# Message-passing kernel: the bucket places' prefix product as one fp32 product of summed one-hots, issued at the front of TensorE's group

## What was changed

`prefix` and `totals` become one fp32 matmul each. Their right side is no longer `hot[:, :, j]` but `tile_hot`, the sum of `hot` over j (128x98, fp32), which VectorE makes with one tensor_reduce in `rank_hots`. `lower` is kept in fp32, and `upper` gives way to the fp32 matrix it was cast from. VectorE's wait for the totals of the group before stands now ahead of the sum instead of ahead of `hot`. On TensorE `prefix` moves from behind `filters` to ahead of `rows`, and so in front of the group's work. On VectorE `degrees` moves from the end of the stage to the place between `rank_hots` and `rest`.

```diff
+    tile_hot = m.spare[:, 0:NBK]
-    lower = work[:, 11416:11480].bitcast(BF16)
-    upper = work[:, 11480:11544].bitcast(BF16)
+    lower = work[:, 11416:11544]
...
             def prefix(g):
-                pe.wait_ge(hot_done, ready(g, 0))
-                for j in range(J):
-                    mm = pe.matmul(ps_rank, lower, hot[:, :, j], start=False, stop=False, skip_group_check=True)
-                mm.then_inc(prefix_made, 1)
+                pe.wait_ge(hots_added, ready(g, 0))
+                pe.matmul(ps_rank, lower, tile_hot, start=False, stop=False, skip_group_check=True).then_inc(prefix_made, 1)
...
             def totals(g):
                 pe.wait_ge(rank_mul, ready(g, 0))
-                for j in range(J):
-                    mm = pe.matmul(ps_rank, upper, hot[:, :, j], start=False, stop=False, skip_group_check=True)
-                mm.then_inc(total_made, 1)
+                pe.matmul(ps_rank, m.below[:, :], tile_hot, start=False, stop=False, skip_group_check=True).then_inc(total_made, 1)
...
                 if here:
+                    prefix(here[0])
                     rows(*here)
                     filters(*here[:2])
-                    prefix(here[0])
                     degrees(*here[:2])
                     totals(here[0])
...
-            nc.vector.tensor_copy(upper, m.below[:, :]).then_inc(tables_put, 1)
...
             def rank_hots(g):
-                dve.wait_ge(total_made, free(g))
                 nc.vector.tensor_tensor(hot, digit, m.hi16[:, bass.ds(g * J, J)].unsqueeze(1).to_broadcast([P, NBK, J]),
                                         ALU.is_equal).then_inc(hot_done, 1)
+                dve.wait_ge(hot_done, ready(g, 0))
+                dve.wait_ge(total_made, free(g))
+                nc.vector.tensor_reduce(tile_hot, hot, AX.X, ALU.add).then_inc(hots_added, 1)
...
                 if before:
+                    degrees(before[0])
                     rest(*before[:2])
                 if here:
                     ranks(*here[:2])
                 if before:
                     low(*before[:2])
                     places(*before[:2])
-                    degrees(before[0])
```

More of the change, by code:

```diff
@@ L872, in filter_stages @@
             sem("rank_hots"), sem("prefix_made"), sem("rank_products"), sem("rank_done"), sem("total_made"))
+        hots_added = sem("rank_hots_added")
         deg_turned, deg_added, gidx_done, pool_turn = (
@@ L1088, in pe_windows @@
             pe.matmul(ps_rank, m.zeros[0:1, 0:P], m.zeros[0:1, 0:NBK], start=True, stop=False, skip_group_check=True)
-            pe.wait_ge(tables_put, 5)
+            pe.wait_ge(tables_put, 4)
             staged(pe, G, stage)
@@ L1294, in dve_windows @@
             dve.sem_inc(nodes_hot, 3)
-            dve.wait_ge(tables_put, 5)
+            dve.wait_ge(tables_put, 4)
             def message(g, s):
@@ L1356, in dve_windows @@
             nc.vector.tensor_copy(node_of, m.iota_w[:, :].unsqueeze(2).to_broadcast([P, P, BT])).then_inc(tables_put, 1)
-            dve.wait_ge(tables_put, 6)
+            dve.wait_ge(tables_put, 5)
             def hot_nodes(b, t, i):
```

## The program it belongs to

```python
h = x @ w_in + b_in
Wij = (ssp(f_ij @ w_f1 + b_f1) @ w_f2 + b_f2) * rcut_ij[:, None]     # ssp: softplus - log 2
agg = segment_sum(h[idx_j] * Wij, idx_i, num_segments=n_atoms)       # idx_i = src, idx_j = dst
out = ssp(agg @ w_o1 + b_o1) @ w_o2 + b_o2
x = layernorm(x + out)
# second layer: xw[src] * dinv[src] * dinv[dst], summed over dst, batch norm, relu; layernorm(x + ...)
```

## Baseline

| | |
|---|---|
| median of 3 runs | 8874.29 us |
| profiled execution: its own time, its span | 8886.3 us, 8883.8 us |
| filter groups in the span, by L1310's first and last start | 298.1 to 5780.3 us |
| busy share of the span: PE, DVE, ACT, POOL | 76%, 55%, 40%, 57% |
| busy in 1000 to 5000 us: PE, DVE, ACT, POOL | 2949, 1965, 1776, 2264 us of 4000 |
| granted TensorE clock in 1000 to 5000 us | 0.63 |
| DMA share in 1000 to 5000 us | 0.15, 43 GB/s |

### Profiler output for the unedited kernel

How to read it: one execution, slowest core, us unless ns; L and a number is a source line. 1 busy time by engine, 2 the same in 40 slices (tenths; PEclk the granted TensorE clock), 3 DMA queues, 4 the chain that set the end, 5 groups by cost and what they waited for, 6 DMA issues and landing times. The chain is left out here.

```text
span 8883.8 us, 157817 instructions
## 1 busy us (share of the span) xinstructions
PE 6782.4 (76%) x46628; PEld 4650.2 (52%) x46628; DVE 4878.9 (55%) x12797; ACT 3580.7 (40%) x5657; POOL 5052.7 (57%) x5275
## 2 busy tenths in 40 slices
PE   6677777777777777777777777766669999999995
PEld 5444544454445445444544454456546666666662
DVE  5444444444444444444444444445567777777775
ACT  2344444444444444444444444400343333333334
POOL 4455555555555555555555555532347777777771
PEclk5566666666666666666666666679879999999996
DMA  5211111111111111111111111179542222222222
GB/s 200 70 43 42 44 43 42 43 44 43 42 43 44 43 42 43 44 43 42 44 43 42 43 44 43 41 297 358 197 143 78 76 77 76 77 77 77 77 76 75
DMA packets 434860, 679.54 MB, mean 76 GB/s; under 512 B 221377, under 2 KB 321649, under 8 KB 421329
## 3 DMA queue, kind: packets, MB, share of 16 engines
q0 software_dynamic: 188976, 349.98, 13.2%
q1 hardware_dynamic: 233152, 305.98, 10.8%
q10 hardware_dynamic: 12496, 21.46, 0.7%
HBM read 441.52 MB, written 235.50 MB: 76 GB/s over the span
## 5 line engine op out<-in xcount | busy, mean ns | idle before, releaser
L1478 POOL DMA_INDIRECT msg_tab<-big x3224 | 3113.4, 966 | 2408.8 <-DVE big L1328 1464.6
L2011 POOL DMA_INDIRECT big<-y_parts,big x1616 | 1580.9, 978 | 551.2 <-issue 493.7
L1310 DVE TENSOR_TENSOR big<-big,ps 128x784 f32<-128x784 bf16 x403 | 391.5, 972 | 2390.9 <-PE ps L1057 2390.9
L1062 PE MATMUL ps<-ident,big 128*1 128x128 f32 x806 | 235.7, 395 | 1442.4 <-DVE arena L1334 1442.4
L2092 ACT CAST big<-ps 128x980 bf16<-128x980 f32 x804 | 784.0, 975 | 1268.1 <-PE ps L2040 1268.1
L2052 PE MATMUL ps<-big 128*128 128x384 bf16 x6566 | 1198.0, 326 | 0.0
L2144 DVE TENSOR_SCALAR big<-big,dstF 128x343 bf16<-128x343 f16 (+2 forms) x3216 | 984.8, 339 | 232.7 <-PE ps L2040 138.0
L1209 ACT COPY big<-ps 128x256 f32<-128x256 f32 x403 | 149.9, 372 | 2161.4 <-PE ps L1017 2161.4
L1031 PEld LDWEIGHTS ps<-big 128*128 128x128 f32 x3224 | 717.2, 327 | 337.4 <-ACT big L1209 337.4
L1062 PEld LDWEIGHTS ps<-ident,big 128*1 128x1 f32 x806 | 34.5, 81 | 1606.7 <-DVE arena L1334 1606.4
L1031 PE MATMUL ps<-big 128*128 128x128 f32 x3224 | 835.8, 441 | 0.5 <-ACT big L1209 0.5
(11 more groups left out here) (277 smaller groups left out, 11244.7 us busy)
## 6 DMA issues: line engine op xcount, KB each, us to landing
arena<-msg_tab SPq DMA_DIRECT2D x98, 1746.0 KB, 8.5
big<-in_edge_attr SPq DMA_DIRECT2D x403, 128.0 KB
msg_tab<-big POOLq DMA_INDIRECT x3224
msg_tab<-big POOLq DMA_DIRECT2D x103, 291.0 KB
big<-y_parts,big POOLq DMA_INDIRECT x1616
big<-h_parts SPq DMA_DIRECT2D x403, 48.0 KB
big<-y_parts SPq DMA_DIRECT2D x2, 4704.0 KB, 32.5
y_parts<-big SPq DMA_DIRECT2D x25, 375.0 KB
```

What stands on the lines that cost most here:

```text
L1310: nc.vector.tensor_tensor(prod, hot, ps_rank.unsqueeze(2).to_broadcast([P, NBK, J]), ALU.mult).then_inc(rank_mul, 1)
L1478: nc.gpsimd.indirect_dma_start(out=m.msg_tab[:, :], out_offset=bass.IndirectOffsetOnAxis(ap=sidx[s][:, j:j + 1], axis=0), in_=row[s][:, j, ...
L2011: nc.gpsimd.indirect_dma_start(out=m.grow[s][:, 3 * D * j:3 * D * j + 3 * D], out_offset=None, in_=m.y_parts[:, :], in_offset=bass.Indirec ...
```

## Timing with the edit

The kernel now needs 14.0% less time.

The changed kernel takes 7631.61 us (median of 4 runs, 7612.12 to 7646.96) beside 8876.28 us for the kernel before (four runs now, three when the 8874.29 was taken): a ratio of 0.8598, 95% interval [0.8576, 0.862]. The forecast was 7530 with a range of 7460 to 7730.

What follows compares the result with a forecast made beforehand. A loop of TensorE and VectorE waits bounds the kernel at 13.637 us a group; then GpSimd at 10.09 + 0.16 + 0.05 = 10.30. Saving 1341 us plus 4 gives 8874.3 - 1345 = 7529, forecast 7530, range 7460 to 7730.

Steps and rivals of the forecast that it cites:

- The loop of two turns: Filter layer: TensorE waits in degrees for VectorE, VectorE in ranks for the prefix; this loop makes the 13.65 us period.
- GpSimd is next: Filter layer after the change: GpSimd, needing 10.09 us a group, becomes the bound, ahead of ScalarE, TensorE and VectorE.
- The moves and the products: Filter layer: the early degree step removes TensorE's 3.59 us wait; fp32 products cut its work from 10.07 to 8.15.
- Prices: Filter layer: at most 0.52 us per fp32 product on TensorE, 0.85 for VectorE's new sum, 1.55 as upper end.
- The overlap term: GpSimd's scatter issues lengthened beside VectorE's work: 0.05 us a group, with 0 and 0.16 as ends.
- The first rival: VectorE's work slows GpSimd's issues: all eight at 1.15 us make the period 11.9, half 11.1 (7850 us); chance 0.08.
- The pauses: GpSimd's scatters: some 30 pauses of 2.07 us each, 64 us in all, 0.16 a group, costing in full.
- Landing: Scatters land 1.32 us after the last issue; a rival had later landing decide from 5.3 us, chance 0.02.
- The sum: Whole forecast: 402 x (13.637 - 10.30) = 1341 us saved in the filter layer, 1345 with the first stages.
- The start: Filter layer's first two stages, where no scatter is due yet: 4 us saved for both.

Runs made afterwards that it cites:

- e1: The kernel before with only VectorE's degree step moved ahead of rest and ranks: 7623.27 us, ratio 0.858.
- e2: The kernel before with only TensorE's prefix, still eight bf16 products, moved ahead of rows and filters: 7600.55 us, ratio 0.8564.
- e3: The changed kernel with the moves of prefix and degrees undone, keeping the fp32 products of the summed one-hots: 8139.92 us, ratio 0.9165.
- e6: The changed kernel with a GpSimd memset of 1x1152 added ahead of each group's scatters: 7965.77 us, ratio 0.8967.
- e7: The kernel before with a GpSimd memset of 1x1152 added ahead of each group's scatters: 8880.01 us, ratio 1.0001.
- e4: The kernel before with both moves (prefix and degrees) but without the sums, eight bf16 products each: 7639.74 us, ratio 0.861.
- e5: The changed kernel with three two-input VectorE steps (hid, rest, low) reading one input, a probe computing other messages: 7551.07 us, ratio 0.8502.

## Afterwards

### Why the prediction was right, and where it was off

*The loop of two turns.* Right. e1 and e2 each cut it at one place, and e3, which leaves it whole, keeps both waits.

*GpSimd is next.* Right, with e6 and e7 as the proof.

*The moves and the products.* The prediction explained both moves but not that one is enough. It priced the products, 2.96 us less and 1.04 more on TensorE, but did not say what they are worth. By its own sums TensorE with the old products needs 10.07 us, which still fits beside GpSimd's; e4 showed it, 7639.74 us.

*Prices.* A product was said to cost at most 0.52, since fewer columns or the higher clock could only make it less. That was wrong: the prefix's two records take 0.75 with the next matmul 0.55 behind (3010.82 to 3011.37), and over the span a prefix product is busy 0.65 us and a totals product 0.60. The sum takes 0.97 where I took 0.85, so the bf16 input did not halve it. Neither decides.

*The overlap term is the one that was mis-sized.* "I take 0.05, with 0 and 0.16 as ends": measured, the mean issue is 990 ns where the back-to-back rows have 955, so 8 x 0.035 = 0.28 us a group, outside both ends. That is 402 x 0.23 = 92 us. The rows for it were there: the earlier trace rows show the first issue of a group at 1.01 beside L1280, which has two inputs in SBUF, in every group. I took the mean of the graph layer as the upper end without asking which VectorE instructions run there. With 0.28, and the pauses at their measured 0.14, the period is 10.09 + 0.14 + 0.28 = 10.51, against the 10.48 of the rank product and 10.50 of the scatters. The first rival, issues slowed by VectorE, came in by a fifth of its 8 x 0.19. The result lies inside the range because the upper end had room for such a part of a rival; the ends of the overlap term itself did not cover it.
The Trainium skill (SBUF — State Buffer, "Who interferes with whom") says that a VectorE instruction with two SBUF inputs contends with a GpSimd instruction that reads SBUF; the trace agrees, with an excess that equals the rest of that instruction, once the indirect DMA counts as one that reads. The same section reports `tensor_tensor` as not stalling a DMA; for this indirect DMA the measurement says otherwise (up to 0.53 us), and it decides. In the prediction I used that section for the 2-port modes and the reduce alone; on the reduce the trace bears it out, since no issue beside the sum L1304 is longer.

*The pauses.* The 28 of them add 54.9 us beyond the 0.305 between two issues, 0.14 a group where 0.16 was forecast. In the kernel before they were 52.7 us. The 1.15 us issue behind each of them in the kernel before is no part of the pause: it starts while L1316, with two inputs in SBUF, runs, and is too long by what is left of it. So the 2.07 that I took for a pause held 0.19 of the overlap that I then priced too low.

*Landing.* The casts start 1.28 to 2.24 us behind the end of the eighth issue they wait for, 1.67 in the mean, where I had 1.32 from one row. It is far from the 5.3 from which it would decide.

*The sum.* Of the 102 us between 7530 and 7631.61, 73 are the period (402 x 0.18). Some 32 more come from the base: the profiled execution was 12 us above the median before and 20 below it now. That is how executions differ, and no step of the prediction. The start gave 2 us back: the first rank product starts 5.6 us earlier, where I took 4.

### What to carry to other kernels

When two engines wait for each other in turns, find the loop and cut it at one place, then look which engine is full; here one moved line gave 14%, and the cheaper arithmetic nothing on top of the moves. The bound that comes next can be read before: the stretch where that engine runs back to back, here the last two groups, gives its floor, and the instructions that will newly overlap it give the rest, by their operands and not by their number. Once two engines run in step, the cost of an overlap belongs to the phase, and taking away one of its causes can make it dearer.

### What the runs showed of the hardware that I had not expected

- An indirect DMA of GpSimd, 0.96 us, is held about 0.13 us after its start until a VectorE tensor_tensor with both inputs in SBUF ends that was running when it started: up to 0.53 us more in the changed kernel, with fp32 and with bf16 inputs (L1277 there, L1303 in e5). One input in PSUM, or a reduce, holds nothing (1217 issues of the changed kernel, 1238 of e5).
- The hold puts the two engines in step: 301 of 403 groups of the changed kernel have an issue 0.12 us ahead of `low`, to 0.003 us.
- A GpSimd memset behind an indirect DMA starts with no gap, and the next DMA 0.17 us behind the memset, where two DMAs are 0.30 apart (e6).
- GpSimd pauses once every 112 scatters, 28 times in 3224, whether it has idle time or not (one kernel, e1, has one more). A pause adds 1.88 us in the mean in the kernel before and 1.96 in the changed one, and from 1.1 to 2.0 in the others. The cause is not known.
